# Zero fills of a count matrix: from ScalarE's queue beside a gather pass to GpSimd's queue in the four stages ahead of it

**Trace summary.** One profiled execution on the slowest core, in us unless ns is written; L12 is line 12 of the kernel. 1 busy time (PEld: TensorE's weight loads), 2 busy tenths in 40 slices (PEclk: granted clock), 3 DMA queues, 4 the chain that ended last, 5 costly groups with the idle time before them and its releaser, 6 DMA issues. The chain is left out here.

```text
span 7021.5 us, 89283 instructions
## 1 busy us (share of the span) xinstructions
PE 4987.2 (71%) x22343; PEld 3991.1 (57%) x22344; DVE 2962.3 (42%) x6988; ACT 1461.7 (21%) x3779; POOL 3406.8 (49%) x3180
## 2 busy tenths in 40 slices
PE   2877587995655486999996753333926688689858
PEld 1777465774334364888886753333625566567645
DVE  5655673221444375000112022114742577567754
ACT  1000483332000083000000320002913122112221
POOL 0777474777277573000001234774833377567710
PEclk8555697998877698999997875556958899889878
DMA  2999461000499763444453545885716488688810
GB/s 64 352 347 318 152 210 38 1 1 1 140 336 339 243 228 120 128 125 126 127 147 103 187 134 166 236 235 153 241 59 198 128 260 265 189 235 266 259 58 23
DMA packets 832044, 1217.88 MB, mean 173 GB/s; under 512 B 120548, under 2 KB 617805, under 8 KB 831849
## 3 DMA queue, kind: packets, MB, share of 16 engines
q1 hardware_dynamic: 386681, 514.07, 25.1%
q0 software_dynamic: 143680, 378.88, 18.6%
q10 hardware_dynamic: 301488, 322.74, 13.0%
HBM read 840.14 MB, written 374.71 MB: 173 GB/s over the span
## 5 line engine op out<-in xcount | busy, mean ns | idle before, releaser
L570 POOL DMA_INDIRECT logit_rows<-tab,src_a x832 | 828.0, 995 | 341.9 <-issue 225.4
L570 POOL DMA_INDIRECT max_rows<-tab,src_a x832 | 786.6, 945 | 383.9 <-issue 235.8
L689 PE MATMUL ps_a<-msg,sel 128*128 128x264 f32 (+2 forms) x2496 | 626.2, 399 | 122.2 <-DVEq L621 68.1
L1565 POOL DMA_INDIRECT moe_x<-xn,slot x100 | 97.2, 972 | 1219.1 <-POOLq L93 1189.3
L689 PEld LDWEIGHTS ps_a<-msg,sel 128*128 128x128 f32 x2496 | 452.7, 191 | 295.4 <-DVE acc L635 106.7
L1244 POOL DMA_INDIRECT counts<-put_n,put_at x400 | 476.6, 1191 | 251.0 <-issue 139.5
L1055 PE MATMUL ps_a<-hl,blocks 128*128 128x256 f32 x2600 | 578.1, 379 | 0.5 <-PE ps_a L1055 0.3
L1055 PEld LDWEIGHTS ps_a<-hl,blocks 128*128 128x128 f32 x2600 | 492.1, 190 | 77.8 <-issue 13.6
L570 POOL DMA_INDIRECT logit_rows<-tab_kv,src_a x416 | 397.5, 956 | 242.6 <-issue 117.7
L2004 DVE TENSOR_TENSOR_SCAN run<-same,run,ps_t 128x512 f32<-128x512 bf16 x416 | 508.5, 1265 | 0.9 <-PE ps_t L1932 0.9
L600 POOL TENSOR_TENSOR msg<-edge_rows,extra 128x1024 f32<-128x1024 f32 x208 | 395.1, 1904 | 197.9 <-DMA edge_rows<-slot_rows 126.0
(11 more groups left out here) (442 smaller groups left out, 9190.6 us busy)
## 6 DMA issues: line engine op xcount, KB each, us to landing
slot_rows<-logit_rows ACTq DMA_DIRECT2D x312, 512.0 KB
edge_rows<-slot_rows SPq DMA_DIRECT2D x312, 512.0 KB
blocks<-counts SPq DMA_DIRECT2D x390, 320.0 KB
seg_rows<-back ACTq DMA_DIRECT2D x208, 512.0 KB
counts<-zeros ACTq DMA_DIRECT2D x130, 320.0 KB
locs<-loc_slots SPq DMA_DIRECT2D x312, 128.0 KB
att<-in_attr_t SPq DMA_DIRECT2D x1248, 32.0 KB
wf<-in_L_ffn_W SPq DMA_DIRECT2D x57, 512.0 KB
```

The lines of the kernel that those rows point to most:

```text
L570: self.nc.gpsimd.indirect_dma_start(out=self.rows[:, (n % Q) * Q + j, :], out_offset=None, in_=table, in_offset=bass.IndirectOffsetOnAxis( ...
L689: nc.tensor.matmul(ps_a[:, n % 8, 0:C], sel[:, b % 2, j, :], rhs, start=True, stop=True).then_inc(summed, 1)
L1565: nc.gpsimd.indirect_dma_start(out=g.moe_x, out_offset=bass.IndirectOffsetOnAxis(ap=slot[:, c, t:t + 1], axis=0), in_=xn[:, t, :], in_offs ...
```

**Old kernel.**

| what | before |
|---|---|
| time, median of 3 | 7018.85 us |
| the profiled execution: its time, its span | 7023.35 us, 7021.5 us |
| busy: PE, PEld, DVE, ACT, POOL | 71%, 57%, 42%, 21%, 49% |
| `edge_steps` begins / its last store is issued | 0.7 / 37.1 us |
| `slot_tables` begins / its last store is issued | 39.8 / 64.7 us |
| `pair_places` begins / VectorE's last instruction starts | 67.6 / 81.5 us |
| `node_rows` begins / its last store is issued | 84.9 / 118.9 us |
| `bulk` behind it issues its first load | 123.2 us |
| first gather: issued | 164.3 us |
| last of the 416 gathers: issued; its rows are used | 719.5 us; 724.2 us |
| the stage behind the pass begins | 729.8 us |
| `counts<-zeros`, from ScalarE's queue | x130, 320 KB each |

**Computes.**

```python
x = x + _L0_gnn_ref(_layernorm(x), edge_attr_64, src, dst, ...)   # softmax over edges; needs eh[src], et[dst], ft[src]
x = x + _L0_ffn_ref(_layernorm(x)[None], ...)[0]                  # 8 experts
x = x + _L1_gnn_ref(_layernorm(x), edge_index, ...)               # below: the user of the counts
...
    for i in range(3):
        mean_nb = segment_sum(h[src], dst, num_segments=n) / deg
        z = mean_nb @ Wl[i] + bl[i] + h @ Wr[i]
        ...
```

**Patch.** The 130 zero fills leave ScalarE's queue in `edge_logits` and are issued as plain DMAs by GpSimd: 40 in `edge_steps`, 24 in `slot_tables`, 16 in `pair_places`, 50 in the `node_rows` of `gnn0`. The memset of the zeros moves from `pair_places` to `edge_steps`. The fills count on a semaphore of their own, `cleared`; GpSimd waits for it in `experts`, before it writes the counts. The 57 fills of `moe_x` stay where they are.

```diff
--- before.py
+++ after.py
@@ -38,6 +38,7 @@
 Q = 4
 ES = 57
 BK = 40
+CLEAR = (40, 64, 80)
 CN = NT * P
 CB = P * CN
 LOOPS = STEPS // W
@@ -159,6 +160,8 @@
                 for m in (g.ident, g.identb):
                     nc.gpsimd.affine_select(out=m[:], in_=m[:], compare_op=ALU.not_equal, fill=1.0, base=0,
                                             pattern=[[-1, P]], channel_multiplier=1).then_inc(consts, 1)
+                o.link(nc.gpsimd.memset(g.zeros[:], 0.0))
+                clear_counts(nc, g, 0, CLEAR[0])
 
             @block.vector
             def _(dve):
@@ -231,6 +234,7 @@
                     nc.gpsimd.indirect_dma_start(
                         out=ids_i[:, q, :, :].rearrange("p c l -> p (c l)"), out_offset=None, in_=g.ins["ids"],
                         in_offset=bass.IndirectOffsetOnAxis(ap=g.row_b[:, q:q + 1], axis=0)).then_inc(loaded, 16)
+                clear_counts(nc, g, CLEAR[0], CLEAR[1])
 
             @block.sync
             def _(sp):
@@ -323,7 +327,7 @@
 
             @block.gpsimd
             def _(pool):
-                nc.gpsimd.memset(g.zeros[:], 0.0)
+                clear_counts(nc, g, CLEAR[1], CLEAR[2])
 
             @block.vector
             def _(dve):
@@ -352,6 +356,13 @@
                 o.link(v.tensor_add(g.place[:], src[:], row[:]))
 
 
+def clear_counts(nc, g, lo, hi):
+
+    for k in range(lo, hi):
+        nc.gpsimd.dma_start(g.counts[k * P * CH * P:(k + 1) * P * CH * P, :].rearrange("(p c) a -> p (c a)", p=P),
+                            g.zeros[:]).then_inc(g.cleared, 16)
+
+
 def by_partition(ap):
 
     return ap.rearrange("(k p) c -> p k c", p=P)
@@ -370,7 +381,7 @@
     return s, 16 * len(pairs)
 
 
-def node_rows(nc, g, srcs, w_drams, cols, bias, sinks, ln=False, xn=None, xt=None, relu_add=None):
+def node_rows(nc, g, srcs, w_drams, cols, bias, sinks, ln=False, xn=None, xt=None, relu_add=None, clears=(0, 0)):
 
 
     S = len(srcs)
@@ -409,6 +420,11 @@
             return rows_t[:, n % 4, k, :]
 
         with nc.Block() as block:
+            if clears[1]:
+                @block.gpsimd
+                def _(pool):
+                    clear_counts(nc, g, *clears)
+
             @block.sync
             def _(sp):
                 for wd, s_, c0 in w_drams:
@@ -748,9 +764,6 @@
                     act.dma_start(g.slot_rows[n].rearrange("p (j d) -> p j d", d=D),
                                   ring.rows[:, b * Q:(b + 1) * Q, value0:value0 + D]).then_inc(kept[b], 16)
                     if pairs:
-                        for k in range(n * (NT + 1) * CH // (STEPS // Q), (n + 1) * (NT + 1) * CH // (STEPS // Q)):
-                            act.dma_start(g.counts[k * P * CH * P:(k + 1) * P * CH * P, :].rearrange("(p c) a -> p (c a)", p=P),
-                                          g.zeros[:]).then_inc(g.filled, 16)
                         if n < ES:
                             act.dma_start(g.moe_x[n * P:(n + 1) * P, :], g.zeros[:, 0:D]).then_inc(g.filled, 16)
                 for b in range(Q):
@@ -1236,7 +1249,8 @@
 
             @block.gpsimd
             def _(pool):
-                pool.wait_ge(g.filled, 16 * ((NT + 1) * CH + ES))
+                pool.wait_ge(g.filled, 16 * ES)
+                pool.wait_ge(g.cleared, 16 * (NT + 1) * CH)
                 for b in range(EC // BK):
                     if b:
                         pool.wait_ge(put, 16 * BK * b)
@@ -1369,7 +1383,7 @@
             eh = p2.sb("eh", [P, NT, 8], F32)
             ath, att, ate = (p2.sb(n, [P, D], F32) for n in ("ath", "att", "ate"))
             we = p2.sb("we", [EA, D], F32)
-            node_rows(nc, g, [g.x], [(g.ins["L0_gnn_W_fc"], 0, 0)], D, None, [(0, D, ft, g.tab8[:, 0:D])], ln=True)
+            node_rows(nc, g, [g.x], [(g.ins["L0_gnn_W_fc"], 0, 0)], D, None, [(0, D, ft, g.tab8[:, 0:D])], ln=True, clears=(CLEAR[2], (NT + 1) * CH))
             bulk(nc, head_dots(ft[:], ath[:], tmp[:], eh[:], 8) + head_dots(ft[:], att[:], tmp[:], et[:], 8) + [
                 ("v", lambda v: v.tensor_mul(we[:], we[:], ate[0:EA, :])),
                 ("v", lambda v: v.tensor_reduce(wee[:], we[:].rearrange("p (h d) -> p h d", h=8), AX_X, ALU.add))],
@@ -2474,7 +2488,7 @@
         g.head_i = sb("head_i", [P, 1], I32)
         g.head = sb("head", [P, 1])
         g.zeros = sb("zeros", [P, CN // CH])
-        g.filled = nc.alloc_semaphore("filled")
+        g.filled, g.cleared = nc.alloc_semaphore("filled"), nc.alloc_semaphore("cleared")
         edge_steps(nc, g)
         slot_tables(nc, g)
         pair_places(nc, g)
```

**Effect.** Change in run time: +0.79%.

The kernel after takes 7073.47 us (median of 8 runs, 7068.65 to 7078.12) against 7019.6 us of the kernel before on the same chip (8 runs, 7011.16 to 7022.81): a ratio of 1.0079, 95% interval 1.0068 to 1.0090, some 55 us slower. The span of the profiled execution went from 7021.5 to 7075.6 us.

What follows compares the result with a forecast made beforehand. The prediction took GpSimd's descriptor making, not transfers, to bound the gather pass. Issuing fills in four earlier stages costs +33 us, the pass gains 2 us: +31 us, to 7050 us, range 7020 to 7078.

Steps and rivals of the forecast that it cites:

- The gather pass gains next to nothing, since GpSimd's descriptor making is its limit: Gather pass: GpSimd's descriptor making, not transfers, is the limit; taking out 42.6 MB of fills gains 2 us.
- The longer descriptor making stands beside VectorE's work; the fills take no part in it: Gather pass: indirect DMAs take 1.59 us beside `sel_t` and pair comparisons, 0.95 us right behind them, regardless of fills.
- Each stage ahead waits until GpSimd has issued its fills, 1.1 us each: 7 + 5 + 4 + 17 = 33 us: Four stages ahead of the gathers: each waits for GpSimd's issuing, estimated 1.1 us per plain DMA, +33 us in all.
- Two terms: Stages ahead: +4 us for 16 fills beside the load of x; about 14 us in all at 0.9 us each.
- put at +7: `edge_steps`: 40 fills last until 47 us against about 39.8, +7 us.
- put at +5: `slot_tables`: 24 fills take 26 us, from 45.7 to 72 against 67.6, +5 us.
- put at +4: `pair_places`: 16 fills run beside the load of x, 17.6 us, +4 us.
- put at +17: `node_rows`: 50 fills take 55 us, from 84.9 to 140 against about 122.5, +17 us.
- some 5 us: Stages ahead, in the faster case: contention left over if plain DMAs are issued at 0.7 us each and hidden.
- The rival that would have made it faster: Gather pass: fills stretch GpSimd's descriptor making, so it falls 29 us; time 6995 us; chance of faster 0.07.
- its other half: Stages ahead: plain DMAs issued at 0.7 us each are hidden by the stages, but for some 5 us.

**Why the prediction was right on the time and wrong on what costs it.**

**The forecast, slower by 31 us to 7050 us, range 7020 to 7078, held; the time is 7073.47 us, near the top of the range.** That it fell inside is luck: the loss was put down to GpSimd's issuing, which cost nothing, and 33 us were reckoned where the stages lost 58. The kernel is slower because the 42.6 MB of zero fills now share the DMA engines with the loads and stores that the stages ahead of the first gather wait for. The first gather is issued at 221.8 us instead of 164.3 us. With the 130 DMAs of GpSimd left in place but cut from 320 to 20 KB, the kernel took 7011.79 us beside 7011.75 of the kernel before: the whole loss was gone. In turn, 24 full fills cost nothing (ratio 1.0001) in a stage that only computes and some 14 us (1.0022) in one that waits for a store and reads it back. That is shown for the bytes; whether the DMA engines or the memory behind them set the rate was not separated.

**"The gather pass gains next to nothing, since GpSimd's descriptor making is its limit": right.** I gave it 2 us; from first to last gather it took 555.2 us before and 556.4 after, although the DMA share fell from 1.01 to 0.88. GpSimd's gap between two gathers is the same 0.30 us in both. The fills ran beside the pass at no cost, and so nothing could be got back for them.

**"The longer descriptor making stands beside VectorE's work; the fills take no part in it": right.** With the fills gone the median and the maximum stayed (947 and 1627 ns). With VectorE's merging of equal pairs moved behind the pass and all fills in place, the maximum was 1196 ns, the mean 0.95 us instead of 1.03, and the pass 33 us shorter. The instruction that builds the selection matrix (`sel_t`), still there, stretched a gather to 1.20 us where it began 0.10 us ahead of it; where it began 0.21 us behind, the gather took 0.95 us. The Trainium skill's page "SBUF — State Buffer", section "SBUF: two separate sides", states that VectorE and GpSimd share a port pair under an exclusive lock. By the same section of the Trainium skill, VectorE takes it in a two-port performance mode, or with two SBUF inputs, and then only against a GpSimd instruction that reads SBUF; whichever of the two engines starts first keeps it for its whole instruction. That the order of start decides agrees with the trace (1.20 against 0.95 us). The comparisons of the pair work have two SBUF inputs, and 24 plain DMAs beside VectorE's two-input instruction of 6.83 us were issued at 12.87/24 = 0.54 us each, as everywhere. That it is this lock was not tested.

**"Each stage ahead waits until GpSimd has issued its fills, 1.1 us each: 7 + 5 + 4 + 17 = 33 us": this step failed.** GpSimd needs 0.54 us for a plain DMA, half of the estimate. It was done issuing at 25.4 us in `edge_steps`, before the stage's own tables were ready at 28 us; by issuing alone the change cost nothing, as the kernel with the 20 KB fills shows. Two terms did not follow from their own numbers either: 16 DMAs at 1.1 us end at 86 us where the stage ended at 85, which is 1 us and not 4, and at 0.9 us each the four stages would lose about 7 us and not 14. What the stages wait for are their own transfers:

- `edge_steps`, put at +7, and `slot_tables`, put at +5, lost 26.0 us together. The step tables are stored 4 bytes at a time, and a table of slots (`dst_slots`) goes out and is read back. SyncE's queue waited for them 19.3 instead of 7.4 us and 12.3 instead of 2.9 us.
- `pair_places`, put at +4, lost 11.6 us. It loads x and two index tables, 3.7 MB, and now 5.2 MB of fills with them. Before, its own transfers filled 0.71 of 17.2 us, which is 12.2 us; the fills at the 335 GB/s of the gather pass before are 15.6 us more, 28 us in all, and the stage takes 28.8.
- `node_rows`, put at +17, lost 20.4 us. Its own transfers filled 0.27 of 38.3 us, which is 10.3 us; its 50 fills, 16.4 MB, are 49 us more at 335 GB/s, 59 us in all, and the stage takes 58.7. It went from a stage bound by its chain of engines (DMA share 0.27) to one bound by transfers (0.94).

Contention of transfers stood in the prediction only as "some 5 us", in the rival. The sums just given are estimates from numbers of the kernel before alone. Over all four stages, 42.6 MB at 335 GB/s are 127 us of full DMA engines, to be laid into 123 us of which 30 are taken: at least 34 us too many. The rest of the 58 us lies in `edge_steps` and `slot_tables`, where the DMA engines also stood partly idle once the fills were out (share 0.23 from 44 to 49 us).

**The rival that would have made it faster, that the fills stretch the descriptor making and the pass falls by 29 us: it did not happen,** for the reason above; its other half, that issue is short and hides, was true (0.54 us) and did not help.

**What is not settled:** with the 80 fills of the first three stages on ScalarE's queue the first two stages lost 13.0 us instead of 26.0, while the two transfer-bound stages took as long (29.4 and 58.9 us). In `edge_steps`, where the fills start at the same time in both kernels, the small stores of the step tables were waited for 12.4 us instead of 19.3. In `slot_tables` the fills also started 18.5 us ahead of the store instead of 10.8, so the 8.5 us gained there cannot be put down to the queue. The Trainium skill's page "DMA: Bandwidth & Descriptors", section "SWDGE vs HWDGE vs iDMA", says that the software and the hardware queues feed different internal queues of each DMA engine, which takes turns between them. Small stores do get through beside both, later than alone (7.4 us without fills). The fills move in packets of 4.1 KB in GpSimd's queue and of 2.3 KB in ScalarE's (8.17 MB in 1983 packets, 8.97 MB in 3937); whether that makes the difference was not tested, and it stays open.

**What to carry to other kernels.**

Moving transfers out of a stage with full DMA engines gains nothing if that stage is bound by something else; read its issue gaps first (here 0.30 us, unchanged). Before moving them into a stage with idle DMA engines, ask what ends that stage: beside a pure computation 7.9 MB were free, beside small stores that are waited for and read back the same 7.9 MB cost some 14 us. Price both the issuing and the bytes, and take the larger: here bytes over bandwidth, not GpSimd's 0.54 us.

**What the runs showed of the hardware that was not expected.**

- A plain DMA of 128 rows of 2,560 bytes costs GpSimd 0.54 us, one of 128 rows of 160 bytes the same 0.54 us; an indirect one of 128 rows 0.95 us and a gap of 0.30 us.
- A fill of 320 KB landed 2.7 us after its issue at best and 10.0 us in the median (28.3 at most) while the queue was full; the fills of 20 KB landed in 1.7 us in the median. The Trainium skill's page "DMA: Bandwidth & Descriptors", section "Anatomy of one DMA — SWDGE (gpsimd) path", gives 2.0 us and the bytes at 436 GB/s, from which I estimate 2.75 us for 320 KB and 2.05 us for 20 KB: the larger agrees with the best case here, and for the smaller the measured 1.7 us decides.
- Fills of GpSimd's queue delayed small stores of SyncE's queue more than fills of ScalarE's queue did, where both kinds began at the same point of the stage: the step tables were waited for 19.3 against 12.4 us (7.4 us without fills).
- A gather's descriptor making took 1.20 us where a 0.48 us instruction of VectorE had begun 0.10 us ahead of it, and 0.95 us where such an instruction began 0.21 us behind its start.
